# A fused attention and mixture-of-experts layer: 17 down products, 71 tiles, gathers released by the last filled tile, gelu signalled at half of the up projection

**Profile.** The page is one execution under the profiler, slowest core; times in us unless marked ns, Lnnn a source line. Parts: engine busy times, 40 slices in busy tenths (PEclk is TensorE's granted clock), DMA queues, the critical chain, the costliest instruction groups (busy, mean ns, idle before and its releaser), DMA issues.

```text
span 1358.2 us, 39788 instructions
## 1 busy us (share of the span) xinstructions
PE 1207.6 (89%) x14648; PEld 1114.4 (82%) x14649; DVE 837.5 (62%) x2226; ACT 443.8 (33%) x805; POOL 589.8 (43%) x694
## 2 busy tenths in 40 slices
PE   5989999999999999999986179999999999999920
PEld 3878988888889888898875179999999999999920
DVE  5676887887978879688885633333333333333336
ACT  2443444334444344344422122222222222222200
POOL 3444457365653656445633410324151350507544
PEclk9989999999999999999987579999999999999975
DMA  4410021030130300302003401212122121214338
GB/s 162 140 50 5 2 92 44 2 102 33 33 103 2 102 33 15 121 2 87 33 22 125 142 29 39 103 39 102 45 92 99 39 102 64 77 35 132 96 111 263
DMA packets 70209, 99.14 MB, mean 73 GB/s; under 512 B 6545, under 2 KB 62497, under 8 KB 68817
## 3 DMA queue, kind: packets, MB, share of 16 engines
q1 hardware_dynamic: 51472, 58.25, 13.4%
q0 software_dynamic: 8256, 29.76, 6.4%
q10 hardware_dynamic: 10368, 9.44, 2.0%
HBM read 60.55 MB, written 36.88 MB: 72 GB/s over the span
## 4 chain that ended last, share of the span: by engine, by line
PE 80%; POOL 6%; DVE 5%; issue 4%; ACT 2%; DMA 2%; SPq 1%; POOLq 0%; ACTq 0%; DVEq 0%
PE pM L1240 12%; PE pA L951 11%; PE pA L1227 10%; PE pS L1227 10%; PE pA L968 10%; PE pM L1082 7%; PE pY L1041 5%; PE pS L973 4%; PE pY L1251 4%; PE pM L1072 1%; POOL h L568 1%; POOL h L565 1%; PE pM L1207 1%; POOL YT L656 1%; PE pM L1101 1%
## 5 line engine op out<-in xcount | busy, mean ns | idle before, releaser
L683 ACT ACTIVATE work<-pA 128x512 f32<-128x512 f32 x224 | 132.5, 596 | 244.1 <-PE pA L951 133.3
L1733 DVE TENSOR_TENSOR YT<-pS,YT 128x704 f32<-128x704 f32 x72 | 64.2, 891 | 200.7 <-ACT YT L893 200.7
L951 PE MATMUL pA<-hT_h,big 128*128 128x512 f32 x512 | 170.6, 399 | 2.3 <-DVE big L1538 1.2
L1240 PE MATMUL pM<-big,hT_h 128*128 x864 | 160.0, 286 | 6.0 <-issue 4.0
L1227 PE MATMUL pA<-big,hC_h 128*128 x576 | 147.4, 338 | 1.1 <-DVE hC_l L1720 1.1
L1240 PEld LDWEIGHTS pM<-big,hT_h 128*128 128x128 f32 x864 | 134.6, 188 | 12.0 <-issue 9.9
L1227 PE MATMUL pS<-big,hC_h 128*128 x576 | 139.5, 324 | 0.0
L1356 DVE STREAM_TRANSPOSE AT<-sm 32x256 f32<-32x256 f32 x256 | 111.2, 434 | 43.5 <-PE pY L1041 37.4
L893 ACT ACTIVATE YT<-pA 128x704 f32<-128x704 f32 x72 | 54.7, 759 | 210.8 <-PE pS L1227 210.8
L1240 PE MATMUL pM<-big,hT_l 128*128 x432 | 121.3, 281 | 0.0
L951 PEld LDWEIGHTS pA<-hT_h,big 128*128 128x128 f32 x512 | 96.1, 188 | 27.7 <-issue 2.8
(11 more groups left out here) (229 smaller groups left out, 2974.1 us busy)
## 6 DMA issues: line engine op xcount, KB each, us to landing
expert_rows<-zrow SPq DMA_DIRECT2D x8, 1152.0 KB, 6.8
YT<-dispatched_rows SPq DMA_DIRECT2D x72, 128.0 KB, 2.1
expert_rows<-YT ACTq DMA_DIRECT2D x72, 128.0 KB, 1.7
work<-w POOLq DMA_DIRECT2D x6, 1408.0 KB, 7.3
x_sb<-x SPq DMA_DIRECT2D x8, 512.0 KB, 7.5
xr<-x SPq DMA_DIRECT2D x8, 512.0 KB, 8.1
rows<-mod_rows SPq DMA_DIRECT2D x8, 512.0 KB, 8.7
x_after_attention<-x SPq DMA_DIRECT2D x8, 512.0 KB, 3.1
```

Of the source, the lines that this page charges most:

```text
L683: nc.scalar.activation(dst, src, ACT.Copy).then_inc(s_pe, 1)
L951: last = mm(pA[:, (KD + 7 * g + i) % 2, :], still, moving, start=(k == 0 and m == 0), stop=(k == KD - 1 and m == 2))
L1240: last = mm(pXY[:, 1, 0:D], still, moving, start=(c == 0 and m == 0), stop=(c == FC - 1 and m == 2))
L1733: v.tensor_tensor(hh[:, :, :], p13[1][:, :, 0:FF // 2], gg[:, :, :], ALU.mult).then_inc(s_mu, 1)
```

**Timings so far.**

| what | value |
|---|---|
| median of 3 runs | 1358.69 us (1355.99 to 1370.32) |
| the profiled execution | 1359.93 us, span 1358.2 us |
| busy | PE 1207.6, DVE 837.5, ACT 443.8, POOL 589.8 us |
| PE busy in 1000 to 1100 us | 99.23 us, granted clock 1.00 |
| PE busy in 1310 to 1358 us | 0.00 us; DVE 32.99, POOL 27.60 us |
| an indirect gather on POOL, 1290 us on | 0.95 us as a rule, 0.30 us between two |
| one batch's finish on DVE | 1.67 + 1.22 + 1.22 us |
| the multiply of a tile on DVE | 1281.27 us, 0.89 us long |
| loads for the finish, issue to landing | x_after_attention 5.3 us, mod_rows 6.0 us |
| out, issue to landing | 3.9 us |

**Task.**

```python
h = layernorm(x) * (1 + ca) + sa                 # x: 8 x 512 x 256
x = x + ga * attention(h, w_qkv, w_out, b_out)   # hierarchical, 16 heads of 64
h = layernorm(x) * (1 + cb) + sb
def ffn(x, router_w, w1, v1, w2, bias):          # D 256, F 704, E 8, TOP_K 2
    scores = softmax(xt @ router_w)
    expert_weights, expert_idx = top_k(scores, TOP_K)
    h = gelu(einsum('td,edf->tef', xt, w1)) * einsum('td,edf->tef', xt, v1)
    y = einsum('tef,efd->ted', h, w2)
    yk = take_along_axis(y, expert_idx[:, :, None], axis=1)
    return sum(expert_weights[:, :, None] * yk, axis=1) + bias
x = x + gb * ffn(h, ...)
```

**Modification.** Four parts. (1) The last chunk of the hidden rows holds its 64 columns twice; against it stand the high part of the weights and, below, their low part. Its low rows meet half of the high part twice. So the last chunk takes two products and not three. The weights get there by a second load of the tail and two small operations for each expert. (2) 71 tiles run, not 72. (3) The two sets of gathers wait for the exact count of stores of the seventh and of the eighth expert; the higher ones go to eight buffers in the first weight slot. (4) ScalarE starts gelu when the first two of the four parts of the up projection are done.

```diff
+RUN = 71
-        y_high = [work[...], x_sb[:, :, :]] + [
-            YT[:, i:i + 2, :].rearrange("p a (c n) -> p (a c) n", n=D) for i in (0, 2)]
-        AHEAD = len(y_high)
+        y_high = [f32(big[:, b * TT * D:(b + 1) * TT * D]).rearrange("p (t n) -> p t n", n=D) for b in range(BATCH)]
...
-            eng.dma_start(w2_raw[0:FTAIL, 5 * D:6 * D], src[5 * P:FF, :]).then_inc(arrived, 16)
+            for half in range(2):
+                eng.dma_start(w2_raw[half * FTAIL:(half + 1) * FTAIL, 5 * D:6 * D],
+                              src[5 * P:FF, :]).then_inc(arrived, 16)
...
             def low_weights(e, n):
                 low(w13_l, w13_raw, w13_h, s_wl)
-                low(w2_l, w2_raw, w2_h, s_wl)
+                nc.gpsimd.tensor_scalar(w2_l[:, 5 * D:6 * D], f32(w2_h)[:, 5 * D:6 * D], 0.5, None,
+                                        ALU.mult).then_inc(s_wt, 1)
+                pool.wait_ge(s_disp, 16 * BATCH * TOPK * TT)
+                pool.wait_ge(s_wl, 2 * e + 1)
+                pool.wait_ge(s_wt, 2 * e)
+                nc.gpsimd.tensor_tensor(w2_h[FTAIL:P, 5 * D:6 * D], w2_raw[FTAIL:P, 5 * D:6 * D],
+                                        f32(w2_h)[FTAIL:P, 5 * D:6 * D], ALU.subtract).then_inc(s_wt, 1)
+                pool.wait_ge(s_wt, 2 * e + 1)
+                low(w2_l[:, 0:5 * D], w2_raw[:, 0:5 * D], w2_h[:, 0:5 * D], s_wl)
...
-            stores = pool.value_load(stores_i[0:1, 1:2], min_val=16, max_val=8 * TILES)
-            pool.wait_ge(s_yst[0], 16)
-            for n in range(2):
-                pool.wait_ge(s_yst[n], stores)
+            def stored(last):
+                counts = [pool.value_load(stores_i[0:1, 2 * last + n:2 * last + n + 1], min_val=16,
+                                          max_val=8 * TILES) for n in range(2)]
+                pool.wait_ge(s_yst[0], 16)
+                for n in range(2):
+                    pool.wait_ge(s_yst[n], counts[n])
+                pool.wait_ge(s_yst[0], 16)
+            stored(0)
...
-            for n in range(2):
-                pool.wait_ge(s_yst[n], 8 * TILES)
+            stored(1)
             for b in range(BATCH):
-                if b >= AHEAD:
-                    pool.wait_ge(s_fb, TT * (b - AHEAD + 1))
-                gather(y_high[b % AHEAD], 1, b, s_yg[b % AHEAD])
+                gather(y_high[b], 1, b, s_yg[b])
...
             def tile(j, n, more):
-                act.wait_ge(s_m1, j + 1)
+                act.wait_ge(s_ma, j + 1)
...
             def up(j, n, arrived, at):
+                    if half == 1:
+                        last.then_inc(s_ma, 1)
                 last.then_inc(s_m1, 1)
...
             def down(j):
-                    for m, (still, moving) in enumerate(parts(rows_c, w)):
+                    pairs = parts(rows_c, w)
+                    if c == FC - 1:
+                        pairs = ((rows_c[0], w[0]), (rows_c[1], w[1]))
+                    for m, (still, moving) in enumerate(pairs):
...
             def gated(j):
+                v.tensor_tensor(hh_flat[:, FF:FC * P], p13[1][:, 1, FF // 2 - FTAIL:FF // 2],
+                                gg[:, 1, FF // 2 - FTAIL:FF // 2], ALU.mult)
                 v.tensor_tensor(hh[:, :, :], p13[1][:, :, 0:FF // 2], gg[:, :, :], ALU.mult).then_inc(s_mu, 1)
...
+            for n in range(2):
+                dve.wait_ge(s_yst[n], 8 * (RUN + 1 - 2 * n))
             for b in range(BATCH):
                 finish(b, b % 2)
```

More of the change, by code:

```diff
@@ L232, in build @@
         slot_all = ints[:, 0:BATCH * TOPK * TT].rearrange("p (b n) -> p b n", b=BATCH)
-        stores_i = ints[:, 64:66]
+        halves_i, stores_i = ints[:, 64:68], ints[:, 68:72]
         endi, nti, cumi = (rows[:, 3, 2 * TILES + i * EXPERTS:2 * TILES + (i + 1) * EXPERTS].bitcast(I32) for i in range(3))
@@ L244, in build @@
                  + [AT[:, :, :, :].rearrange("p a b n -> p (a b n)")[:, i * TT * D:(i + 1) * TT * D] for i in range(2)]]
-        y_high = [work[:, 4 * TT * D:5 * TT * D].rearrange("p (t n) -> p t n", n=D), x_sb[:, :, :]] + [
-            YT[:, i:i + 2, :].rearrange("p a (c n) -> p (a c) n", n=D) for i in (0, 2)]
-        AHEAD = len(y_high)
+        y_high = [f32(big[:, b * TT * D:(b + 1) * TT * D]).rearrange("p (t n) -> p t n", n=D) for b in range(BATCH)]
+        assert BATCH * TT * D <= SLOT
         gates = x2[:, 3, 0:TOPK * BATCH * TT].rearrange("p (k b t) -> p k b t", k=TOPK, b=BATCH)
@@ L304, in build @@
         s_win, s_win2 = sem("s_win"), sem("s_win2")
+        s_wt = sem("s_wt")
+        s_ma = sem("s_ma")
         s_xh, s_hdh = sem("s_xh"), sem("s_hdh")
@@ L309, in build @@
         s_xs, s_yst, s_xf, s_out = ([sem(f"s_{n}{i}") for i in range(2)] for n in ("xs", "yst", "xf", "out"))
-        s_yg = [sem(f"s_yg{i}") for i in range(AHEAD)]
+        s_yg = [sem(f"s_yg{b}") for b in range(BATCH)]
         s_plan = sem("s_plan")
@@ L456, in _ @@
             load_rows(1, 1)
-            with sp.Fori(0, TILES // 2 - 1) as pair:
+            with sp.Fori(0, RUN // 2 - 1) as pair:
                 for n in range(2):
@@ L460, in _ @@
                     load_rows(pair * 2 + (n + 2), n)
+            sp.wait_ge(s_tx, RUN - 2)
+            load_rows(RUN - 1, 0)
             sp.wait_ge(s_plan, 1)
@@ L636, in weights @@
                 load_weights(pool, e, s_win2)
-                pool.wait_ge(s_win2, 48 * e - 48)
+                pool.wait_ge(s_win2, 64 * e - 64)
                 high(w13_h, w13_raw, s_wh)
@@ L836, in group2 @@
                 if tail(b) and not head(b):
-                    act.wait_ge(s_win, 48)
+                    act.wait_ge(s_win, 64)
                     high_weights(0)
@@ L873, in _ @@
             over_batches(act, body)
-            act.wait_ge(s_win, 96)
+            act.wait_ge(s_win, 128)
             high_weights(1)
@@ L903, in _ @@
             tile(1, 1, True)
-            with act.Fori(1, TILES // 2 - 1) as pair:
+            with act.Fori(1, RUN // 2) as pair:
                 tile(pair * 2, 0, True)
                 tile(pair * 2 + 1, 1, True)
-            tile(TILES - 2, 0, True)
-            tile(TILES - 1, 1, False)
-            store_rows(TILES - 1, 1)
+            tile(RUN - 1, 0, False)
+            store_rows(RUN - 1, 0)
         @block.tensor
@@ L1238, in down @@
                     rows_c = (hid_h[:, c // 3, c % 3, :], hid_l[:, c // 3, c % 3, :])
-                    for m, (still, moving) in enumerate(parts(rows_c, w)):
+                    pairs = parts(rows_c, w)
+                    if c == FC - 1:
+                        pairs = ((rows_c[0], w[0]), (rows_c[1], w[1]))
+                    for m, (still, moving) in enumerate(pairs):
                         last = mm(pXY[:, 1, 0:D], still, moving,
-                                  start=(c == 0 and m == 0), stop=(c == FC - 1 and m == 2))
+                                  start=(c == 0 and m == 0), stop=(c == FC - 1 and m == 1))
                 last.then_inc(s_m2, 1)
@@ L1274, in _ @@
                     tile(turn * 6 + (2 * i + 1), 1, turn * 3 + i)
[L1275 to L1279, removed]
+            tile(RUN - 1, 0, RUN // 2, more=False)
+            down(RUN - 2)
+            hidden_transposed(RUN - 1)
+            down(RUN - 1)
         @block.vector
@@ L1452, in first_expert_low @@
                 v.tensor_tensor(w13_l, w13_raw, f32(w13_h), ALU.subtract).then_inc(s_wl, 1)
-                v.tensor_tensor(w2_l, w2_raw, f32(w2_h), ALU.subtract).then_inc(s_wl, 1)
+                v.tensor_scalar(w2_l[:, 5 * D:6 * D], f32(w2_h)[:, 5 * D:6 * D], 0.5, None, ALU.mult).then_inc(s_wt, 1)
+                dve.wait_ge(s_wt, 1)
+                v.tensor_tensor(w2_h[FTAIL:P, 5 * D:6 * D], w2_raw[FTAIL:P, 5 * D:6 * D],
+                                f32(w2_h)[FTAIL:P, 5 * D:6 * D], ALU.subtract)
+                v.tensor_tensor(w2_l[:, 0:5 * D], w2_raw[:, 0:5 * D], f32(w2_h)[:, 0:5 * D],
+                                ALU.subtract).then_inc(s_wl, 1)
             def keep_residual(b):
@@ L1709, in result_rows @@
                     did(v.tensor_tensor(gates[:, which, :, :], scratch[:, 2, :, :], scratch[:, 3, :, :], ALU.add))
-                did(v.tensor_scalar(stores_i[:, 0:1], cumf[:, EXPERTS - 2:EXPERTS - 1], 1.5, 0.5, ALU.add, ALU.mult))
-                v.tensor_scalar(stores_i[:, 1:2], stores_i[:, 0:1], 16.0, None, ALU.mult).then_inc(s_plan, 1)
+                for last in range(2):
+                    tiles_ = cumf[:, EXPERTS - 2 + last:EXPERTS - 1 + last]
+                    for n, add in enumerate((0.5, -0.5)):
+                        did(v.tensor_scalar(halves_i[:, 2 * last + n:2 * last + n + 1], tiles_, add, 0.5, ALU.add, ALU.mult))
+                v.tensor_scalar(stores_i, halves_i, 16.0, None, ALU.mult).then_inc(s_plan, 1)
             def take_rows(j, n):
@@ L1756, in _ @@
             tiles(0)
-            with dve.Fori(1, TILES // 2 - 1) as pair:
+            with dve.Fori(1, RUN // 2 - 1) as pair:
                 tiles(pair)
```

(12 more changed lines are left out.)

**Outcome.** Run time went down by 2.8%.

| | before | after |
|---|---|---|
| median | 1359.16 us (1355.99 to 1370.32, 4 runs) | 1323.85 us (1322.84 to 1328.15, 4 runs) |
| ratio of the times | | 0.9719, 95% interval 0.9671 to 0.9767 |
| profiled execution, span | 1359.93 us, 1358.2 us | 1322.84 us, 1321.1 us |

The medians lie 35.3 us apart, and the ratio, applied to the 1358.69 us of before, gives 1320.5 us, or 38.2 us.

The account below looks back on a forecast made before the run. The prediction took TensorE to bound the expert stage, with the gather tail behind it: 1358.7 - 8.5 (products) - 6.9 (empty tile) - 13 (tail) = 1330.3 us. It predicted 1330 us, 8 in 10 between 1322 and 1338.

Parts of the forecast that it names:

- TensorE as the bound, 0.12 us for each product: Expert stage: TensorE runs without visible wait, so each product left out of 71 tiles is paid back, 8.5 us.
- The early gelu brings nothing by itself: Between up projection and transposes: starting gelu half an up projection sooner removes no TensorE wait, so no gain alone.
- The extra multiply of 64 columns fits easily: Ahead of the transposes: with gelu started sooner, the added multiply fits; before, the multiply ended 0.35 us before them.
- One tile less: 6.9 us: Expert stage: the 72nd tile, always empty work, is dropped, giving 6.9 us.
- The tail: 13 us: After the last result copy: gathers start some 16 us before it, cutting 56.5 us to some 43.5, 46 at worst.
- the last filled tile would be three before the last one run: End of the expert stage: estimated place of the last filled tile, which the higher gathers wait for.
- The wait for the last store: Tail: 2.7 us for the last store, counted before the eight finishes of 4.2 us.
- The loads for the finish: Tail: x and row loads cost about 1.1 us in each of six finishes, 6.6 us at worst.
- The way to a slower kernel: Expert weights: extra GpSimd steps make TensorE wait over 5 us in each of six experts, 1365 us; chance 0.01.
- The sum: Whole kernel: savings of 8.5, 6.9 and 13 us taken from 1358.7 us give 1330.3 us.

**Why the prediction was right in the tail and wrong in the tiles.**

**The measured gain.** The kernel went from 1359.16 to 1323.85 us (ratio 0.9719), 37.1 us between the profiled spans. The main causes are two. First, a tile's mean period fell from 7.011 to 6.794 us, half of it by the product left out and half by the earlier gelu, which makes 70 x 0.217 = 15.2 us, and one tile of 7.0 us is gone: 22 us, where the trace has 21.8. Second, the tail behind the last result copy fell from 56.5 to 43.2 us. The other 1.9 us lie ahead of the first result copy, a point that came anywhere from 802.8 to 815.7 us in the profiled executions of this study; the change isn't credited with them.

**TensorE as the bound, 0.12 us for each product: the size was right, the reason incomplete.** The forecast said that every product left out of a busy TensorE is paid back, 8.5 us in all. With the 17 products put in alone, the kernel took 1363.21 us, not less than before (ratio 1.0027, 1.0002 to 1.0051), and the mean period was 7.018 us for 7.011. The product's 0.12 us came through only together with the earlier gelu: 6.908 us with the gelu alone, 6.794 with both.

**"The early gelu brings nothing by itself": this is the step that failed.** It was argued from the 0.35 us by which the multiply ended ahead of the transposes and from TensorE's rows, which show no wait for the multiply. That tile was one with more time left; in every second tile it was 0.24 us. A TensorE "without a visible wait" was not quite so either: the page of before has 4.0 us of "issue" ahead of the down products. But the gelu's new signal alone, with all 18 products, took the kernel to 1351.35 us (ratio 0.9933, 0.9899 to 0.9967) and the mean period to 6.908 us. With the gelu put back behind the whole up projection in the full change, the kernel took 1341.05 us instead of 1323.85: this one wait is worth 17.2 us in the full change, and 8.4 us alone, as without it the product left out gives nothing.

**What took its place.** TensorE's instruction queue (the sequencer that hands the products to the engine) works ahead of it. It must pass the wait for the multiply before it can issue the transposes and the 24 up products; behind them come the register instructions of the next tile, three table reads of 0.30 us that start 0.6 to 0.8 us apart, and each sixth tile a branch of 0.22 us. Before, at a turn of the loop, the queue stood at that wait from 1106.4 to 1107.3 us, the last register instruction began at 1112.4, and the queued products had ended at 1112.26: TensorE stood until 1112.65, for which the waits show only "issue". After, the last one began at 1100.8 and the products ended at 1101.04. Over six tiles the mean loss was 0.14 us a tile before, 0.27 with the 17 products alone (the multiply then ends 0.06 us before the transposes in every second tile, and the queue has no lead left there), and 0.04 with the early gelu. The granted clock of TensorE was 1.00 from 860 to 1260 us in the profile of each of these runs, so it has no part in the differences. One more register read a tile, with no matmul added, took 0.336 us a tile more in the kernel before (1388.74 us), which shows that these instructions are exposed. The Trainium skill, Perfetto Trace Analysis, section Sequencer Loop, says that the sequencer pushes engine instructions into a queue and executes control instructions in its own code. The rows here agree, as no product is issued between 1109.7 and 1112.4. The Trainium skill, DMA: Bandwidth & Descriptors, section Latency and other measured facts, gives about 600 ns as the floor of a `tensor_load`. The rows have 0.30 us for the load itself, and 0.6 to 0.8 us from one read to the next with its register instructions; the measurement decides here.

**The extra multiply of 64 columns fits easily.** True with the early gelu (0.72 us are left before the transposes), false without it: with the 17 products alone, this multiply and the shorter down products together took the time left from 0.24 to 0.06 us in every second tile and from some 0.35 to some 0.21 us in others.

**One tile less: 6.9 us.** Right; a tile's mean period was 7.0 us.

**The tail: 13 us.** Right, by the mechanism given. The forecast put the higher gathers 16 us before the last result copy and the tail at 43.5 us; they started 15.3 us before it, and the tail was 43.2 us. Its estimate that the last filled tile would be three before the last one run was met too. The wait for the last store, put at 2.7 us, took 1.9. The loads for the finish, put at up to 6.6 us of waiting, took 3.5 us for mod_rows, and 1.3 us went to waits for the output buffers. With the gathers changed alone the kernel took 1345.29 us (ratio 0.9867) and the tail 41.0 us, as 23.4 us of the gathers lay beside the tiles, and the tiles' intervals did not grow beside them (6.78 and 6.65 us for 6.77 and 6.64), the very last one aside.

**The way to a slower kernel**, weights that come too late by the extra steps on GpSimd, did not show. With the 17 products alone the periods repeat with the loop, and TensorE's waits from 812 to 1290 us are 5.7 us of "issue" ahead of the down products and none for weights.

**The sum.** 8.5 + 6.9 + 13 = 28.4 us was forecast. The tiles gave 21.8 instead of 15.4 us, and these 6.4 us are, within the edges of the stretch, the lost time that the early gelu took away: (0.14 - 0.04) x 70 = 7 us.

**What to carry to other kernels.**

A matrix engine that looks busy and shows no wait can still lose time to its own instruction queue: compare the period of a loop's turn with that of its other steps, and look for register reads and branches at the place where "issue" stands. The wait just ahead of a long run of products decides how far the queue gets ahead, so a multiply that ends some 0.6 us earlier can be worth as much as a product left out (0.103 and 0.12 us a tile here), even where nothing waits for it in the profile. Where a saving shortens the time that covers such a wait, move the signal first; then measure the two together and apart.

**What the runs showed that had not been expected.**

- A saving and its cover are one thing: 17 products alone +0.007 us a tile, gelu alone -0.103 us, both -0.217 us.
- With one register read more in the full change, the queue alone needed 7.1 us for a tile's instructions against 6.75 us of products, so by the price of one read (0.6 to 0.7 us: the next one after 1098.0 starts at 1098.6 us) the queue with three reads needs an estimated 6.4 to 6.5 us. The kernel after stands some 0.3 us a tile from the next limit.
- GpSimd issued gathers beside the running tiles without a visible effect on them. In the kernel before, the 32 lower gathers ran from 1223.3 to 1263.1 us, and the copies' intervals there (6.78, 7.61, 6.78, 7.03, 6.78 us) are those of other tiles.
